# A graph transformer on one core: the layers' stages split finer and reordered, and the edge blocks spread by another rule

## What was changed

Stages become smaller: "context" is split into the transpose of the exponentials (`ek_t`), the transpose of the queries (`q_t`) and the products; the softmax sums of the queries become a stage `q_norm`; "attend" and "queries" go by pairs of tiles, "down" by half tiles, and the layer norm behind "attend" becomes `ln2`. They are put in another order. The last two groups' queries and transposes stand around "finish", with buffers of their own, and a layer begins with the attends of two groups. Edge blocks are placed at equal steps of an estimate of VectorE's spare time (a stage's time less VectorE's own work in it), instead of equal steps of time.

```diff
-    def feed_forward_down(l, s):
-        for i in range(tiles(s)):
-            put(3.5, "down", l, s, i)
-
-    def project(l, s):
+    def feed_forward_down(l, s, i):
+        for h in range(2):
+            put(1.75, "down", l, s, i, h)
+
+    def attend(l, s, i):
+        put(1.8, "attend", l, s, i)
+
+    def keys(l, s):
         put(1.05 * tiles(s) / GT, "h1_t", l, s)
         put(3.5 * tiles(s) / GT, "keys", l, s)
-        put(3.6 * tiles(s) / GT, "queries", l, s)
+
+    def queries(l, s):
+        for i in range(pairs(s)):
+            put(1.8, "queries", l, s, i)
+
+    def turn(stage, l, s):
+        put(1.05 * tiles(s) / GT, stage, l, s)
+
+    def context(l, s):
+        put(3.7 * tiles(s) / GT, "context", l, s)
 
     now = lambda: sum(us for _, us in stages)
-    for s in range(NGR + 2):
-        if s < NGR:
-            put(1.05, "x_t", s)
+    END, PRE = NGR - 1, NGR - 2
+
+    def last_groups(l):
+
+        queries(l, PRE)
+        context(l, PRE)
+        keys(l, END)
+        put(0.0, "q_norm", l, PRE)
+        queries(l, END)
+        turn("q_t", l, PRE)
+        turn("ek_t", l, END)
+        context(l, END)
+        put(12.0, "finish", l)
+        put(0.0, "q_norm", l, END)
+        turn("q_t", l, END)
+
+    for s in range(NGR):
+        put(1.05, "x_t", s)
         if s >= 2:
-            put(5.6, "context", 0, s - 2)
-        if 1 <= s <= NGR:
-            project(0, s - 1)
-        if s < NGR:
-            put(4.6, "feats", s)
+            turn("ek_t", 0, s - 2)
+        if s >= 1:
+            put(1.05, "h1_t", 0, s - 1)
+        if s >= 2:
+            context(0, s - 2)
+        if s >= 1:
+            put(3.5, "keys", 0, s - 1)
+        if s >= 2:
+            turn("q_t", 0, s - 2)
+        if 1 <= s <= PRE:
+            queries(0, s - 1)
+        put(1.15 * tiles(s), "feats", s)
+        if 1 <= s <= PRE:
+            put(0.0, "q_norm", 0, s - 1)
     mixed = now()
-    for l in range(LAST):
-        put(12.0, "finish", l)
-        for s in range(NGR + 2):
-            if s < NGR:
-                put(3.6 * tiles(s) / GT, "attend", l, s)
-            if s >= 2 and s != NGR:
-                put(5.6, "context", l + 1, s - 2)
-            if 1 <= s <= NGR:
-                feed_forward_down(l, s - 1)
-                put(0.0, "h1", l, s - 1)
-            if s == NGR:
-                put(5.6, "context", l + 1, s - 2)
+    turn("ek_t", 0, PRE)
+    last_groups(0)
+    for l in range(DEPTH):
+        for s in range(2):
+            for i in range(pairs(s)):
+                attend(l, s, i)
+            put(0.0, "ln2", l, s) if s == 0 else None
+        feed_forward_up(l, 0)
+        put(0.0, "ln2", l, 1)
+        for s in range(1, NGR + 1):
+            if 2 <= s < NGR:
+                attend(l, s, 0)
+                if l < LAST:
+                    put(0.0, "q_norm", l + 1, s - 2)
+                    turn("ek_t", l + 1, s - 2)
+                for i in range(1, pairs(s)):
+                    attend(l, s, i)
+                put(0.0, "ln2", l, s)
+                if l < LAST:
+                    context(l + 1, s - 2)
+            for i in range(tiles(s - 1)):
+                feed_forward_down(l, s - 1, i)
+                if i == 0 and 2 <= s < NGR and l < LAST:
+                    turn("q_t", l + 1, s - 2)
+                if i == 0 and s == NGR and l < LAST:
+                    turn("ek_t", l + 1, PRE)
+            put(0.0, "h1" if l < LAST else "total", *((l, s - 1) if l < LAST else (s - 1,)))
             if s < NGR:
                 feed_forward_up(l, s)
-            if 1 <= s <= NGR:
-                project(l + 1, s - 1)
-    put(12.0, "finish", LAST)
-    for s in range(NGR + 1):
-        if s < NGR:
-            put(3.6 * tiles(s) / GT, "attend", LAST, s)
-        if s >= 1:
-            feed_forward_down(LAST, s - 1)
-            put(0.0, "total", s - 1)
-        if s < NGR:
-            feed_forward_up(LAST, s)
+                if l < LAST:
+                    keys(l + 1, s - 1)
+                    if s < END:
+                        queries(l + 1, s - 1)
+        if l < LAST:
+            last_groups(l + 1)
     added = now()
...
-    apart = (added - edges_at - 65.0) / (NB + 4)
+
+
+    OTHERS_US = {"context": lambda l, s: 0.9, "keys": lambda l, s: 2.2 * tiles(s) / GT, "queries": lambda *a: 1.4,
+                 "q_norm": lambda l, s: 3.0 * tiles(s) / GT, "attend": lambda *a: 0.7, "up": lambda *a: 0.5,
+                 "ln2": lambda l, s: 4.5 * tiles(s) / GT, "down": lambda *a: 0.2, "finish": lambda l: 12.0,
+                 "h1": lambda l, s: 4.5 * tiles(s) / GT, "total": lambda s: 1.2 * tiles(s) / GT}
+    spare, most, at, room = [], 0.0, 0.0, 0.0
+    for item, us in stages:
+        inside = edges_at + 45.0 <= at <= added - 20.0
+        spare.append(most if inside else None)
+        at += us
+        if inside:
+            room += us - (OTHERS_US[item[0]](*item[1:]) if item[0] in OTHERS_US else 0.0)
+            most = max(most, room)
+    apart = most / (NB + 4)
+    blocks = []
     for k in range(NB + 4):
-        beside.append((edges_at + 45.0 + k * apart, ("edge", k)))
+        blocks.append((k * apart, ("edge", k)))
         if 2 <= k <= NB + 1:
-            beside.append((edges_at + 45.0 + (k + 0.5) * apart, ("edge_exp", k)))
+            blocks.append(((k + 0.5) * apart, ("edge_exp", k)))
     beside.append((added - 6.0, ("join", 0)))
     order, at = [], 0.0
-    for item, us in stages:
-        while beside and beside[0][0] <= at:
+    for (item, us), free in zip(stages, spare):
+        while blocks and free is not None and blocks[0][0] <= free:
+            order.append(blocks.pop(0)[1])
+
+        whole = item[0] != "down" or item[3:] == (0, 0) or item[3] % 2 == 0 and item[4] == 0
+        while beside and beside[0][0] <= at and (whole or beside[0][1] != ("sort", COUNT_STEP)):
+            if beside[0][1] == ("join", 0):
+                order += [block for _, block in blocks]
+                blocks = []
             order.append(beside.pop(0)[1])
         order.append(item)
...
-        qT_of = lambda l, s: qT_out if l == LAST and s % 2 else qT_in
-        q_loaded = lambda l, s: (d_qin[0], 16 * nth(l, s)) if l < LAST else \
-            (d_qin[s % 2], 16 * (s // 2 + 1 + (s + 1) % 2 * NGR * LAST))
+
+        q_home = lambda l, s: 1 if s == 1 else 2 if l == LAST and s % 2 else 0
+        qT_of = lambda l, s: (qT_in, hT1, qT_out)[q_home(l, s)]
+        q_loads = [(l, s) for l in range(DEPTH) for s in range(NGR)]
+        q_loaded = lambda l, s: (d_qin[q_home(l, s)], 16 * sum(q_home(*g) == q_home(l, s)
+                                                              for g in q_loads[:q_loads.index((l, s)) + 1]))
+
+        h1T_of = lambda s: hT2 if s == END else hT1
+        qn_of = lambda s: gT[0:R, 2000:2000 + GT * D] if s == END else qn
...
                 elif stage == "queries":
+                    l, s, i = at
+                    b = full(n)
+                    bv = b[0:R, :].rearrange("p (a d) -> p a d", d=DH)
+                    mx = qst[0:R, 2 * i * HM:(2 * i + 2) * HM]
+                    if i == 0 and nth(l, s) > 1:
+                        e.wait_ge(q_set, nth(l, s) - 1)
+                    step(e.tensor_reduce(mx, bv, AX.X, ALU.max))
+                    e.tensor_tensor(qn_of(s)[:, 2 * i * D:(2 * i + 2) * D].rearrange("p (a d) -> p a d", d=DH), bv,
+                                    bc(mx.unsqueeze(2), [R, 2 * HM, DH]), ALU.subtract).then_inc(v_done, 1)
+                elif stage == "q_norm":
...
+                    qa = qn_of(s)[:, 0:tiles(s) * D].rearrange("p (a d) -> p a d", d=DH)
+                    sm = qst[0:R, 0:tiles(s) * HM]
+                    e.wait_ge(q_exp, nth(l, s))
+                    step(e.tensor_reduce(sm, qa, AX.X, ALU.add))
+                    step(e.reciprocal(sm, sm))
+                    e.tensor_tensor(qa, qa, bc(sm.unsqueeze(2), [R, tiles(s) * HM, DH]), ALU.mult).then_inc(q_set, 1)
+                elif stage == "context":
...
                 elif stage == "attend":
+                    l, s, i = at
+                    if i == 0:
+                        e.wait_ge(*x_loaded(l + 1, s))
+                    b, xa = full(n), x_of(l + 1, s)[:, 2 * i * D:(2 * i + 2) * D]
+                    e.tensor_tensor(xa, b[0:R, :], xa, ALU.add).then_inc(v_done, 1)
+                elif stage == "ln2":
                     l, s = at
-                    X = x_of(l + 1, s)
-                    e.wait_ge(*x_loaded(l + 1, s))
-                    for i in range(pairs(s)):
-                        b, xa = full(n + i), X[:, 2 * i * D:(2 * i + 2) * D]
-                        e.tensor_tensor(xa, b[0:R, :], xa, ALU.add).then_inc(v_done, 1)
-                    e.wait_ge(v_done, v_end("attend", l, s))
-                    normalise(by_tile(X[:, :]), by_tile(h2b[:, :]), tiles(s)).then_inc(h2_set, 1)
-                elif stage == "down" and at[2] % 2:
-                    l, s, i = at
+                    if s == 1:
+
```

(131 more changed lines are left out.)

## What the kernel has to compute

```python
# graph part, per head h
feats = einsum('nd,hdo->hno', xn, Ws) + bs
score = a_s[:, src] + a_d[:, dst] + aw_e * elem + ab
w = exp(-relu(score / 20.0))
pooled = segment_sum(w * feats[:, dst], src)
out = pooled / segment_sum(w, src)
# four layers
h = _layernorm(x, ln1_g[i], ln1_b[i])
q = softmax(split(h @ Wq[i]) * scale, axis=-1)
k = softmax(split(h @ Wk[i]) * scale, axis=-2)      # over all rows
context = einsum('bhnd,bhne->bhde', k, split(h @ Wv[i]))
x = x + einsum('bhnd,bhde->bhne', q, context) @ Wo[i] + bo[i]
h = _layernorm(x, ln2_g[i], ln2_b[i])
x = x + gelu(h @ W1[i] + b1[i]) @ W2[i] + b2[i]
```

## The kernel as it stood

| what | us |
|---|---|
| median of 3 runs | 3806.83 |
| lowest and highest | 3800.44, 3814.88 |
| the profiled execution, its own time | 3815.0 |
| span of the profile | 3813.1 |
| TensorE (PE) busy | 3363.9 (88%) |
| VectorE (DVE) busy | 2360.0 (62%) |
| GpSimd (POOL) busy | 1977.6 (52%) |
| ScalarE (ACT) busy | 1165.0 (31%) |
| mean granted TensorE clock | 0.945 |

### Profiler output for the unedited kernel

How to read it: one execution, slowest core, us unless ns; L and a number is a source line. 1 busy time by engine, 2 the same in 40 slices (tenths; PEclk the granted TensorE clock), 3 DMA queues, 4 the chain that set the end, 5 groups by cost and what they waited for, 6 DMA issues and landing times.

```text
span 3813.1 us, 43794 instructions
## 1 busy us (share of the span) xinstructions
PE 3363.9 (88%) x13948; PEld 2367.0 (62%) x13948; DVE 2360.0 (62%) x6183; ACT 1165.0 (31%) x2070; POOL 1977.6 (52%) x1745
## 2 busy tenths in 40 slices
PE   6887999999899999989988887887999999869989
PEld 4565666666666666656655655665766666545557
DVE  6897889944344444434466766766766766549941
ACT  2332223333223333323333323322333343312220
POOL 2220002777777777777746666666777777600000
PEclk8898999999899999989999999998999999879989
DMA  3332011221312222222234444455555555821224
GB/s 92 111 99 86 29 42 44 42 43 33 80 35 45 45 45 45 51 62 45 45 97 114 132 124 119 121 139 143 147 156 144 151 154 133 103 54 65 78 101 154
DMA packets 226434, 338.50 MB, mean 89 GB/s; under 512 B 52502, under 2 KB 180009, under 8 KB 225956
## 3 DMA queue, kind: packets, MB, share of 16 engines
q0 software_dynamic: 67840, 119.33, 16.2%
q1 hardware_dynamic: 120452, 161.93, 13.0%
q10 hardware_dynamic: 37920, 54.45, 5.0%
HBM read 247.40 MB, written 87.29 MB: 88 GB/s over the span
## 4 chain that ended last, share of the span: by engine, by line
PE 55%; DVE 23%; DMA 6%; POOL 5%; issue 5%; ACT 4%; DVEq 1%; SPq 0%; ACTq 0%
PE bank_v L1508 15%; PE bank_a L1493 13%; PE bank_e L1550 5%; POOL arena L641 5%; PE bank_a L1414 4%; PE bank_v L1437 3%; PE bank_v L1568 3%; PE bank_v L1400 3%; DMA arena<-gather_table,arena 3%; PE bank_v L1658 2%; PE bank_a L1341 2%; DVE st L862 2%; ACT hT L691 1%; DVE h L886 1%; DVE qst L1120 1%
## 5 line engine op out<-in xcount | busy, mean ns | idle before, releaser
L672 POOL DMA_INDIRECT edge_records<-acc x800 | 968.1, 1210 | 646.7 <-issue 646.7
L641 POOL DMA_INDIRECT arena<-gather_table,arena x880 | 943.1, 1072 | 478.2 <-issue 241.6
L1493 PE MATMUL bank_a<-hT,W_sb 128*128 128x500 f32 (+1 forms) x1664 | 709.2, 578 | 32.4 <-ACT hT L691 27.1
L1508 PE MATMUL bank_v<-W_sb,gT 128*125 128x256 f32 x3200 | 734.7, 386 | 0.1
L1508 PEld LDWEIGHTS bank_v<-W_sb,gT 128*125 128x125 f32 x3200 | 601.0, 190 | 113.9 <-issue 25.4
L1493 PEld LDWEIGHTS bank_a<-hT,W_sb 128*128 128x128 f32 x1664 | 317.2, 193 | 359.1 <-issue 300.6
L1550 PE MATMUL bank_e<-arena 128*125 128x260 f32 x1760 | 479.0, 419 | 0.0
L1550 PEld LDWEIGHTS bank_e<-arena 128*125 128x125 f32 x1760 | 336.8, 202 | 51.7
L691 ACT ACTIVATE gT<-bank_a,cols 128x500 f32<-128x500 f32 (+1 forms) x416 | 272.2, 661 | 288.6 <-PE bank_a L1493 283.2
L691 ACT ACTIVATE hT<-bank_a,cols 128x500 f32<-128x500 f32 (+1 forms) x208 | 145.4, 748 | 694.4 <-PE bank_a L1341 692.4
L990 DVE TENSOR_TENSOR arena<-arena 128x1024 f32<-128x1024 f32 x220 | 269.0, 1223 | 108.3 <-ACT arena L811 93.3
(11 more groups left out here) (266 smaller groups left out, 4453.7 us busy)
## 6 DMA issues: line engine op xcount, KB each, us to landing
residual<-xs SPq DMA_DIRECT2D x60, 500.0 KB
xs<-residual SPq DMA_DIRECT2D x60, 500.0 KB
arena<-edge_rows ACTq DMA_DIRECT2D x220, 125.0 KB
queries<-qT_out SPq DMA_DIRECT2D x48, 500.0 KB
qT_in<-queries ACTq DMA_DIRECT2D x42, 500.0 KB
arena<-gather_table,arena POOLq DMA_INDIRECT x880
edge_records<-acc POOLq DMA_INDIRECT x800, 2.6
slice_weights<-arena SPq DMA_DIRECT2D x12, 1000.0 KB, 5.0
```

What stands on the lines that cost most here:

```text
L641: e.indirect_dma_start(g_of(j)[:, i, :], None, table_d, bass.IndirectOffsetOnAxis(ap=rec[:, TE * j + i, 0:1].bitcast(I32), axis=0))\
L672: e.indirect_dma_start(rec_d, bass.IndirectOffsetOnAxis(ap=pos_i[:, f:f + 1], axis=0), r3[:, f, :], None).then_inc(d_rec, 16)
L1493: o = e.matmul(b[:, 0:n], W[:, k, f * P:(f + 1) * P], hv[:, k, 0:n], start=k == 0, stop=k == KC - 1)
L1508: o = e.matmul(b[0:R, i % 2 * D:(i % 2 + 1) * D], gv[:, f, i * R:(i + 1) * R], W2_sb[:, f * D:(f + 1) * D], start=False, stop=f == FB - 1 ...
```

## Measured

Change in run time: +0.64%.

The changed kernel takes 3830.2 us (median of 10 runs, 3822.84 to 3840.37) against 3806.75 us before (median of 10): a ratio of 1.0064, interval [1.0051, 1.0077]. It is slower by 0.64%, where 2.2% faster was forecast. The profiled execution has a span of 3827.7 us.

A forecast was written before the change was run, and what follows sets the result against it. TensorE was taken to bound the kernel through the four layers, held up between layers and beside edge blocks. The terms 48 + 50 - 15 = 83 us off 3807 gave 3724 us, range 3655 to 3790.

The forecast's parts named there:

- 12 us back at each of four steps between layers, 48 in all: Between layers, a step costs about 24 us; matmuls due anyway fill gaps, giving back half, 12 us, four times: 48 us.
- 50 us from smaller pieces in the layer beside the blocks: In the layer beside edge blocks, TensorE loses about 100 us; smaller VectorE pieces and block placing win half, 50 us.
- the waits that the forecast named: TensorE's waits beside edge blocks: VectorE's accumulation, 130.3 us in 52 waits, and the normalised rows, 52.2 us.
- moved blocks cost 15 us net: In the last layer, an estimated 15 blocks move onto full GpSimd, costing about 15 us more than the layer before saves.
- the scatters may clip the gain of two steps: 800 record scatters need 1.19 us plus issue each; where layers run ahead, part of two steps' gain is waited out.
- The prediction's way to a slower kernel: Last layer waits for gathers throughout, about 5.5 us a block; earlier gains lost at scatters: about 3840 us; slower 0.06.

## Afterwards

### Why the prediction was wrong

**The main cause.** The change is slower because of its new order of the first pass, the one ahead of layer 0: that layer's matrix M, which its attends need, comes 55.8 us later, at 424.2 instead of 368.4 us. With that pass alone put back in the old order (all but its last two groups) the kernel took 3779.0 us, 0.8% faster than before instead of 0.6% slower. The largest part of it is one wait: TensorE stands 72.9 us, in 11 waits of up to 9.3 us, with the second half of the queries' transposes, for PSUM banks that the keys hold until VectorE has taken their maximum. With these transposes alone moved ahead of the keys M came at 394.9 us and the kernel took 3795.9 us, 0.5% faster than before; which of the other moved stages makes the remaining delay of M stays open. A second loss of nearly the same size is the spread of the blocks by VectorE's spare time: with equal steps of time put back alone it took 3792.1 us, also 0.6% faster than before. Either loss by itself would have left the change faster; together they outweigh what the rest brings. With the queries' transposes moved ahead of the keys, and the blocks at equal steps, it took 3754.1 us, 1.5% faster than before.

**The delay is carried through.** The first pass's delay is not made good by faster layers: VectorE's sort is late with it, so the first scatter of edge records begins at 689.6 instead of 639.3 us, the last at 1950.9 instead of 1915.5, and the blocks can't begin before. In the changed kernel the chain of work that ended last runs through all 800 scatters (25% of the span in their rows alone); before, it ran through none. Moving only the transposes ahead of the keys brought the first and the last scatter forward by 29.4 and 29.8 us. The Trainium skill says in "PSUM — Partial Sum Buffer", section "Engine vs sequencer instructions", that the queues of ScalarE, VectorE and GpSimd are strictly first in, first out; the trace agrees, as the keys' maximum ran at 180.72 us behind a sort piece, 6.65 us after the keys' matmuls had ended (170.55 + 3.52).

**Point by point.** The prediction was a sum of three terms and a fourth left in the range. The moments at which ScalarE begins to evict the M of layers 0, 1, 2 and the last cut the span into five pieces, which measure them:

- "12 us back at each of four steps between layers, 48 in all": this is the step that failed. First, I took the step into layer 0 for one like the others and put the pass ahead of it at nothing, though the diff reorders it. The piece up to it gave +55.8 instead of -12 us, a miss of 68. Second, the other steps gave less than 12: in the 100 us around M, TensorE's busy time times clock rose from 85.48 x 0.85 to 85.00 x 0.90 at layer 1, and from 85.36 x 0.85 to 84.85 x 0.88 at layer 2, so by some 4 and 2 us. The piece between these two M's did shrink by 15.9 us, but not at its steps: between them the same 1662 matmuls took 418.7 us instead of 434.0, at full clock both times. In that piece TensorE had waited 17.2 us, 12 times, for the normalised queries, and now waits 2.1 us, once; the sum had no term for this. In layer 0 this wait shrank as well (17.5 to 1.8 us), but a new one for the keys' exponentials took its place (15.4 us), and the piece came out at +4.5.
- "50 us from smaller pieces in the layer beside the blocks": right in size, only in part in mechanism, so in part luck. At the same spread of blocks the piece to the last M fell from 959.1 to 903.7 us, 55 us, where 12 for its step and 50 were forecast. But there the waits that the forecast named fell by only 14 us, the one for VectorE's accumulation from 64.1 to 53.3 and the one for the normalised rows from 6.9 to 3.3. Of the rest, a wait of 22.6 us for ScalarE's writes of the keys' exponentials went, the one for the normalised queries fell from 10.2 to 3.6, and TensorE was busy 16.5 us less for the same work, as its granted clock rose from 0.93 to 0.95.
- "moved blocks cost 15 us net": right mechanism, size too small. 12 blocks moved (15 estimated); they cost 65.7 us in the last layer and saved 28.4 in layer 2, so 37 us net by the traces, and 46 by the ratios (1.0064 against 0.9943). The last layer takes about 5.8 us a block at either spread: 726 us from its M to its last attend for 125 blocks before, 798 for 137 after. I had read the full GpSimd from the rows, and then still charged the blocks mostly with TensorE's work. Part of these us may come from the blocks' places within the layers, which the same edit moves.
- "the scatters may clip the gain of two steps": it was left in the range, and it was at the limit. TensorE waited 3.9 us for the records behind the last scatter, so it was ahead of them by that much: faster layers 0 and 1 alone could not have brought the blocks forward, only an earlier first scatter could.

The last piece, at equal steps of time, gave -11.6 us (1199.3 to 1187.7); it holds blocks, a part of the last step and all that follows, and no run takes these apart.

Put together: +55.8 + 4.5 - 15.9 - 55.4 - 11.6 + 37.3 = 14.7 us, the difference of the two spans (14.6). The medians differ by 23.5 us, as the two profiled executions are not the median ones.

**The other side.** The prediction's way to a slower kernel, gathers bounding the last layer and earlier gains lost at the scatters, named 3840 us and one of the two causes rightly; it did not name the first pass, without which the gathers would not have turned the sign (3779.0 us with the old first pass and the new spread).

### What to carry to other kernels

Where stages share a small ring of PSUM banks in program order, a stage set behind a producer inherits that producer's eviction, with all that its evicting engines have queued ahead of it; so follow every moved stage through the banks it reuses, in each pass that the diff reorders, not only in those that it is meant for. When work is spread by one engine's spare time, look first which engine has none where the work goes: 12 blocks moved into a layer in which GpSimd was full cost about 5.5 us each there. A sum of measured gains should hold a line for each reordered stretch, a loss included, and each gain should be looked for afterwards at the place for which it was forecast: the 15.9 us between two steps were not won at the steps.

### What the runs showed of the hardware

**Short waits halve the clock behind them.** In the first pass of the changed kernel, TensorE alone (start us, us, engine line op, tiles, count, idle before and its releaser):

```profile
204.32 0.59 PE L1433 MATMUL bank_a<-ident,qn 125*128 125x125 f32 x4
214.26 1.10 PE L1433 MATMUL bank_a<-ident,qn 125*128 125x125 f32 x4 [9.35 <-ACT ekT L768]
215.15 5.00 PE L1491 MATMUL bank_v<-Wqkv,hT 128*125 128x256 f32 x16
```

and the 16 matmuls in the kernel before:

```profile
209.22 3.62 PE L1400 MATMUL bank_v<-Wqkv,hT 128*125 128x256 f32 x16
```

After 9.35 us without work four transposes like those ahead of it take 1.10 instead of 0.59 us, and the 16 matmuls behind them 5.00 instead of 3.62. The granted clock was 1.00 in the 0.59 us, 0.50, the lower of two levels, in the 1.10 us, 0.72 from there to 220 us, and 1.00 again from 220 to 225 us. So such a wait costs some 2 us more than it lasts, and the stretch from 200 to 300 us shows a granted clock of 0.85, a mean of the two levels 1.2 and 2.4 GHz, where 0.93 was granted before.

**A gather's row on GpSimd is not its transfer.** The gathers' rows in the chain are 0.94 to 1.56 us, and behind the last one the transfer takes another 5.17 us. The Trainium skill says in "Perfetto Trace Analysis", section "DMA Instruction — SWDGE (GPSIMD)", that the profiler ends such a row when the descriptors are written, not when the data has moved; the chain agrees. What filled GpSimd was therefore issuing: 73 gathers with 77.75 us of rows and about 0.3 us between two make 99 us of the 100 from 2700 to 2800 us.
